# Spreading a row factor by two DMAs instead of TensorE transposes, in a graph attention kernel

## The edit

From batch 2 on, `g_row` is not made by TensorE. SyncE writes `g_col` to a row of 1024 values in DRAM, in natural order, which is 1024 separate elements of 4 bytes; it waits until that write has landed, and loads the row to all 128 partitions of a new tile `g_wide` (512 KB). ScalarE copies `g_wide` to `g_row` once the last edge-weight tile of the batch before is made, between its marks of chunks 2 and 3. On SyncE's queue both DMAs, with their waits, stand ahead of that turn's load of `x`, its adjacency loads and its store. The factors of batches 0 and 1 are still spread by TensorE. The two instructions of `exp_of_negative_part` become two functions in the same order.

```diff
...
 AX = mybir.AxisListType
 
 
-def graph_attention_kernel(nc, x, adj, adj_turned, params, out):
+def graph_attention_kernel(nc, x, adj, adj_turned, params, g_rows, out):
     BATCHES, P, TILES, D = x.shape
     N = TILES * P
     HT = TILES // 2
...
     FILLS = 5
     DRAINS = 4
     LAST = BATCHES - 1
+    SPREAD = 2
     STREAMED = TILES - 2
     LAST_STREAMED = HT
     LAST_GROUPS = ((0, 3), (3, 6), (6, 7), (7, 8))
...
         b_col = sb("b_col", [P, TILES])
         q_col = sb("q_col", [P, 2, TILES])
         g_col = sb("g_col", [P, TILES])
+        g_wide = sb("g_wide", [P, N])
         tiny_row = sb("tiny_row", [P, 2, NW])
         num = sb("num", [P, TILES, NW])
         rden = sb("rden", [P, TILES])
...
         sjmax_ready, m_ready = sem("sjmax_ready"), sem("m_ready")
         factors_ready, b_ready = sem("factors_ready"), sem("b_ready")
         g_filled, v_ready = sem("g_filled"), sem("v_ready")
+        g_written, g_spread = sem("g_written"), sem("g_spread")
         g_head_filled, head_weighted = sem("g_head_filled"), sem("head_weighted")
         head_marked, adj_head_loaded = sem("head_marked"), sem("adj_head_loaded")
         edges_ready, weighted, weights_read = sem("edges_ready"), sem("weighted"), sem("weights_read")
...
                 wait(sp, edges_ready, CHUNKS * (n - 2) + c + 1)
                 sp.dma_start(adj_cols[:, slot], adj_turned[n, :, 2 * c:2 * c + 2]).then_inc(adj_loaded[slot], 16)
 
+            def spread_factor(n):
+                sp.wait_ge(factors_ready, n + 1)
+                sp.dma_start(g_rows[n].rearrange("o (t p) -> p (o t)", p=P), g_col[:, :],
+                             allow_slow_non_contiguous=True).then_inc(g_written, 16)
+                sp.wait_ge(g_written, 16 * (n - SPREAD + 1))
+                sp.wait_ge(g_filled, n)
+                sp.dma_start(g_wide[:, :], g_rows[n].to_broadcast([P, N])).then_inc(g_spread, 16)
+
             def store(n):
                 sp.wait_ge(res_ready, n + 1)
                 sp.dma_start(out[n], tiles(res[:, :])).then_inc(stored, 16)
...
             for c in range(CHUNKS):
                 load_adj(1, c)
             for n in range(BATCHES):
+                if SPREAD <= n + 1 < BATCHES:
+                    spread_factor(n + 1)
                 if n + 3 < BATCHES:
                     load_x(n + 3)
                 if n + 2 < BATCHES:
...
 
             def exp_factors(n):
                 act.wait_ge(wh_ready, n + 1)
+                wait(act, g_written, 16 * (n - SPREAD))
                 nc.scalar.activation(g_col[:, :], wh[:, n % 2, :, 0], ACT.Exp, scale=FACTOR)
                 nc.scalar.activation(q_col[:, n % 2], wh[:, n % 2, :, 1], ACT.Exp, scale=-FACTOR
                                      ).then_inc(factors_ready, 1)
...
             def exp_shifted(n):
                 act.wait_ge(m_ready, n + 1)
                 nc.scalar.activation(b_col[:, :], wh[:, n % 2, :, 1], ACT.Exp, bias=minus_m[:, 0:1]).then_inc(b_ready, 1)
+
+            def copy_factor(n):
+                act.wait_ge(g_spread, 16 * (n - SPREAD + 1))
+                act.wait_ge(weighted, TILES * n)
+                nc.scalar.activation(g_row[:, :], g_wide[:, :], ACT.Copy).then_inc(g_filled, 1)
 
             def mark_edges(n, c):
                 slot = CHUNKS * (n % 2) + c
...
                 nc.scalar.activation(edges[:, 2 * c:2 * c + 2], adj_cols[:, slot], ACT.Relu,
                                      scale=LARGE).then_inc(edges_ready, 1)
 
-            def exp_of_negative_part(n):
+            def negative_part(n):
                 act.wait_ge(y_ready, n + 1)
                 nc.scalar.activation(ey[:, :], y[:, :], ACT.Relu, scale=-1.0).then_inc(neg_ready, 1)
+
+            def exp_of_negative_part(n):
                 act.wait_ge(neg_ready, n + 1)
                 nc.scalar.activation(ey[:, :], ey[:, :], ACT.Exp, scale=-1.0).then_inc(ey_ready, 1)
 
...
                             drain_wh(n + 1, i)
                         exp_factors(n + 1)
                 if n > 0:
+                    negative_part(n - 1)
+                if n > 0:
                     exp_of_negative_part(n - 1)
                 if n < LAST:
                     exp_shifted(n + 1)
                     drain_sum(n + 1)
                     mark_edges(n + 1, 2)
+                    if n + 1 >= SPREAD:
+                        copy_factor(n + 1)
                     mark_edges(n + 1, 3)
             for k, (t0, t1) in enumerate(LAST_GROUPS):
                 cols = slice(t0 * D, t1 * D)
...
                 if n == 0:
                     fill_m(n + 1)
                 sum_source(n, 5)
-                fill_g(n + 1)
+                if n + 1 < SPREAD:
+                    fill_g(n + 1)
                 finish_tiles(n)
             pe.wait_ge(smax_ready, 1)
             nc.tensor.transpose(prep[0][:, 0:P], smax_all[:, 0:1].to_broadcast([P, P]), ident[:, :]
...
         value = np.ascontiguousarray(value)
         arrays[f"in_{name}"] = value
         args.append(nc.dram_tensor(f"in_{name}", value.shape, mybir.dt.from_np(value.dtype), kind="ExternalInput").ap())
+    args.append(nc.dram_tensor("g_rows", (batches, 1, nodes), FP32, kind="Internal").ap())
     args.append(nc.dram_tensor("out", rows.shape, FP32, kind="ExternalOutput").ap())
     graph_attention_kernel(nc, *args)
     r = run_bass_kernel_spmd(nc, [arrays], core_ids=[0])
```

## What the kernel has to compute

```python
h = jnp.maximum(_layernorm(x, axis=-1), 0.0)          # x: 8 x 1024 x 128, fp32
Wh = jnp.einsum('bni,oi->bno', h, W)
si = Wh @ a1
sj = Wh @ a2
e = jax.nn.leaky_relu(si[:, :, None] + sj[:, None, :], negative_slope=ALPHA)
attention = jnp.where(adj > 0, e, NEG_INF)            # adj: 8 x 1024 x 1024, int32
attention = jax.nn.softmax(attention, axis=-1)
h_prime = jnp.einsum('bij,bjo->bio', attention, Wh)
return x + jax.nn.elu(h_prime)
```

## Where the time went without the edit

| What | Value |
|---|---|
| Median of 3 runs | 165.16 us (164.92 to 165.16) |
| The profiled execution's own time | 165.9 us |
| Its span | 164.0 us |
| TensorE matmul busy | 154.4 us (94%) |
| VectorE busy | 138.2 us (84%) |
| ScalarE busy | 108.2 us (66%) |
| Mean granted TensorE clock | 0.985 |
| DMA | 42.32 MB, mean 258 GB/s |

### Profiler output for the unedited kernel

One profiled execution on the slowest core, in us unless ns is written; L12 is line 12 of the kernel. 1 busy time (PEld: TensorE's weight loads), 2 busy tenths in 40 slices (PEclk: granted clock), 3 DMA queues, 4 the chain that ended last, 5 costly groups with the idle time before them and its releaser, 6 DMA issues.

```text
span 164.0 us, 3386 instructions
## 1 busy us (share of the span) xinstructions
PE 154.4 (94%) x1349; PEld 152.9 (93%) x1349; DVE 138.2 (84%) x253; ACT 108.2 (66%) x158; POOL 60.7 (37%) x43
## 2 busy tenths in 40 slices
PE   7989999999999999999999999999999999999900
PEld 7979999999999999999999999999999999999900
DVE  1849978999989988999889988999889448997880
ACT  3189869869958499449948598549949866050350
POOL 2435030453462606371453516280454026312220
PEclk9999999999999999999999999999999999999985
DMA  5999999999999994499709992599311000300321
GB/s 164 316 412 425 425 422 416 418 418 420 428 412 367 421 420 184 143 401 420 318 6 342 416 418 110 178 402 424 152 56 76 0 0 2 132 0 0 134 93 41
DMA packets 7794, 42.32 MB, mean 258 GB/s; under 512 B 864, under 2 KB 1504, under 8 KB 3808
## 3 DMA queue, kind: packets, MB, share of 16 engines
q1 hardware_dynamic: 7776, 42.08, 64.5%
HBM read 37.88 MB, written 4.19 MB: 257 GB/s over the span
## 4 chain that ended last, share of the span: by engine, by line
PE 91%; DVE 4%; ACT 2%; issue 1%; DVEq 0%
PE acc L717 67%; PE prep L693 8%; PE prep L682 4%; PE acc L757 4%; PE g_row L709 4%; DVE xn L609 1%; PE prep L700 1%; DVE num L589 1%; DVE hT L595 1%; PE prep L702 1%; DVE y L602 1%; ACT y L397 1%; PE prep L717 1%; ACT wh L315 1%; DVE rden L593 0%
## 5 line engine op out<-in xcount | busy, mean ns | idle before, releaser
L717 PE MATMUL acc<-v,weights 128*128 128x129 f32 x1008 | 118.6, 275 | 0.0
L717 PEld LDWEIGHTS acc<-v,weights 128*128 128x128 f32 x1008 | 115.4, 192 | 0.5 <-issue 0.2
L481 DVE SCALAR_TENSOR_TENSOR weights<-g_row,q_col,edges 128x1024 f32<-128x1024 f32 x63 | 78.1, 1273 | 4.1 <-PE g_row L709 4.0
L338 ACT ACTIVATE edges<-adj_cols 128x2048 bf16<-128x2048 int32 x31 | 59.0, 1907 | 24.4 <-DVE weights L481 22.4
L248 POOL TENSOR_TENSOR v<-wh,b_col 128x1032 f32<-128x1032 f32 (+2 forms) x9 | 15.4, 1720 | 40.4 <-ACT b_col L332 40.4
L254 POOL TENSOR_TENSOR y<-num,rden 128x1024 f32<-128x1024 f32 x7 | 13.3, 1896 | 23.6 <-DVE rden L505 23.6
L260 POOL TENSOR_TENSOR res<-ey,xs 128x1024 f32<-128x1024 f32 x7 | 16.5, 2356 | 14.0 <-DVE ey L509 14.0
L243 POOL TENSOR_TENSOR rstd<-var,neg_half 128x8 f32<-128x8 f32 (+1 forms) x9 | 13.5, 1503 | 14.6 <-DVE var L443 14.2
L454 DVE SCALAR_TENSOR_TENSOR xn<-xs,stats,rstd 128x128 f32<-128x128 f32 x64 | 18.0, 340 | 0.3 <-POOL rstd L243 0.3
L693 PE MATMUL prep<-w_all,hT 128*128 128x130 f32 x128 | 15.9, 276 | 0.1
L693 PEld LDWEIGHTS prep<-w_all,hT 128*128 128x128 f32 x128 | 15.0, 191 | 0.4 <-ACT hT L300 0.3
(11 more groups left out here) (52 smaller groups left out, 78.8 us busy)
## 6 DMA issues: line engine op xcount, KB each, us to landing
adj_cols<-in_adj_turned SPq DMA_DIRECT2D x31, 1024.0 KB, 13.0
xs<-in_x SPq DMA_DIRECT2D x7, 512.0 KB, 5.8
out<-res SPq DMA_DIRECT2D x7, 512.0 KB, 3.0
adj_cols<-in_adj_turned SPq DMA_DIRECT2D x2, 512.0 KB, 6.6
xs<-in_x SPq DMA_DIRECT2D x2, 256.0 KB, 2.9
out<-xn SPq DMA_DIRECT2D x2, 192.0 KB, 3.1
w_all<-in_params SPq DMA_DIRECT2D x1, 129.0 KB, 3.7
out<-xn SPq DMA_DIRECT2D x2, 64.0 KB, 3.8
```

What stands on the lines that cost most here:

```text
L338: nc.scalar.activation(edges[:, 2 * c:2 * c + 2], adj_cols[:, slot], ACT.Relu, scale=LARGE).then_inc(edges_ready, 1)
L481: nc.vector.scalar_tensor_tensor(weights[:, jt], g_row[:, :], q_col[:, n % 2, jt:jt + 1], edges[:, jt], ALU.max, ALU.min).then_inc(weighte ...
L717: return nc.tensor.matmul(bank_of(i, n), weights[:, jt, i * P:(i + 1) * P], v[:, n % 2, jt], start=jt == 0 and (i % 3 == 0 or alone), stop ...
```

## Expected

TensorE was taken to bound the kernel; instead of falling by 0.87 us, a turn grows by about 1 us over some five turns, part of the transposes given back at the ends: +4.5 us, 169.7 us, range 160.5 to 178 us.

## Measured

The kernel now needs 37.5% more time.

The changed kernel takes 226.88 us (226.58 to 227.72, 4 runs) against 165.07 us (164.92 to 165.16, 4 runs) for the kernel before: a ratio of 1.375, 95% interval 1.371 to 1.379. It is 61.8 us slower. The profiled execution spans 224.6 us, against 164.0 us.

The account below looks back on a forecast made before the run.

Parts of the forecast that it names:

- two loops through the write: Per turn, factors to row to next factors, 19.1 us, and adjacency loads waiting for the write, 19.3 us, against TensorE's 17.3 us.
- The saving: On TensorE, six batches lose eight transposes of 0.87 us each, so at most 5.2 us go.
- The write, put at 4 to 7 us: SyncE's write of 1024 single factors, 64 per engine, estimated from a load's fixed part up; likeliest 5.5 us.
- The broadcast, put at 3.5 us: The 512 KB load spreading the factors, estimated from a 256 KB load that landed in 2.9 us on a quiet queue.
- From the row to the next factors: After the copy: 1.4 us for the first weight tile, then 7.6 us from TensorE's sums to ready factors.
- The row loop: Per turn: 7.6 us to the factors, write 5.5, broadcast 3.5, copy about 1.1, first weight tile 1.4; 19.1 us.
- The adjacency loop: Adjacency loads wait for the write; the first chunk lands at 20.1 us, then marks and drains: about 19.3 us per turn.
- The number of turns: Growth of about 1 us per turn over some five turns, part of the removed transposes given back at the ends: +4.5 us.
- The strongest way to the other side: Write lands within 4 us, both loops stay near 17.3 to 17.6 us, kernel about 161.5 us; chance of faster 0.28.

## Looking back

### Why the prediction was wrong

The forecast was 169.7 us, slower by 4.5 us, in a range of 160.5 to 178 us; measured were 226.88 us. The direction was right, and so was the mechanism in the main: two loops through the write that compete with TensorE. The write, the broadcast and the way from the row to the next factors were all put too small.

**The main cause.** The kernel is 61.8 us slower because the write of 1,024 elements of 4 bytes side by side lands 8.9 us after its issue, in a loop that runs once per batch for six batches, and is followed by a broadcast load of 6.3 us. With the same factors written in another order, as 128 runs of 32 bytes, the write landed in 1.4 us in its middle turns (3.35 us at most) and the kernel took 174.1 us: 52.8 of the 61.8 us go with the way the row is written (in a middle turn 7.5 us of write and 2.0 us of broadcast). The other 8.9 us stay, because the loop was still longer, 18.4 to 22.5 us, than the 18.16 us that a turn took before.

- **The saving (right).** Six times eight transposes of 0.87 us left TensorE's stream. Nothing of it reached the end, since TensorE then sat idle 51.6 us before its sums.
- **The write, put at 4 to 7 us, likeliest 5.5 us (the step that failed).** It took 8.8 to 9.1 us. The estimate started from the fixed part of a load and added for the number of elements that each DMA engine moves. The trace shows all packets moved between 0.9 and 1.6 us after the issue, and the landing 7.3 us later. The page "DMA: Bandwidth & Descriptors" of the Trainium skill, section "Anatomy of one DMA — SWDGE (gpsimd) path", says of another issuing path that most of a DMA's fixed cost of about 2 us is the wait for the target memory's write receipt; the trace agrees in where the time lies, and differs in its size here. What makes it long is that the elements lie side by side. Written 64 bytes apart, the same 1,024 landed in 2.6 to 3.4 us and the kernel took 176.8 us; written 16 bytes apart 3.0 to 4.1 us and 179.6 us; with only 512 of them, but side by side, 9.2 to 10.5 us and 224.5 us. (In these three the broadcast read a row of `x` instead; with the runs of 32 bytes it read the row that had been written.) The same page's "Specifications" say that under 512 bytes a DMA engine does a read-modify-write. All the pieces written here, of 4 or 32 bytes, are under it, and these writes landed between 1.4 and 10.5 us, so being under 512 bytes does not set the time here. That updates of one small piece of memory wait for one another would fit these runs, but is argued and not seen, and it does not explain why the same write took 12 us when the loads were issued ahead of it; the trace has no view of the memory.
- **The broadcast, put at 3.5 us (too small).** It took 6.1 to 6.3 us with the load of x and the adjacency loads issued right behind it, and 4.9 us in the last batch, where neither follows. With the write shortened it took 3.6 to 5.3 us with those loads behind it, so they are not all of it. Nor is it the long write alone: with 512 elements side by side and a write of 9.2 to 9.6 us ahead of it, it took 3.9 to 6.6 us. The rest stays open.
- **From the row to the next factors, put at 1.4 + 7.6 = 9.0 us (too small, and along the wrong path).** It took 11.8 us. The estimate let TensorE begin to sum 1.4 us after VectorE's first tile and counted the 7.6 us from the start of the sums. But the next factors also wait for VectorE and ScalarE: a mark of edges may only run when VectorE has made four tiles, and the drains of the products stand behind that mark on ScalarE. In the kernel before:

```profile
65.29 2.48 DVE L481 SCALAR_TENSOR_TENSOR weights<-g_row,q_col,edges 128x1024 f32<-128x1024 f32 x2 [0.65 <-PE g_row L709]
...
73.82 1.91 ACT L338 ACTIVATE edges<-adj_cols 128x2048 bf16<-128x2048 int32 x1 [2.37 <-DVE weights L481]
75.64 1.14 ACT L315 ACTIVATE wh<-prep 128x390 f32<-128x390 f32 x3
```

  The factors were done at 77.13 us there, 11.84 us after the first tile. So this length did not grow: it was there before, hidden because the factors were not needed before TensorE's transposes at 82.5 us, and it is 11.8 us again in the changed kernel. With the row written as runs of 32 bytes it was 11.81 us with TensorE at its full clock, so there it is not the sums that set it. TensorE's part was nevertheless late too: it also waits for the copy of each accumulator bank, the sums begin 3.1 us after the first tile instead of 1.4 us, and in the turn from 85.55 us a group of 32 matmuls took 5.5 us instead of 3.7 us, at a granted clock of 0.70.
- **The row loop in sum.** 8.9 + 6.3 + 1.0 + 11.8 us make the measured 28.1 us (but for rounding), where 5.5 + 3.5 + 1.1 + 9.0 us had made 19.1 us. Of the 9 us between them the write has 3.4, the broadcast 2.8 and the way from the row to the next factors 2.8. With the write alone put right, the estimate would have been 22.5 us.
- **The adjacency loop, put at 19.3 us (right that it exists, too small).** With the row made by TensorE as before, and only the DMAs and their waits left in place, the kernel took 213.0 us, with turns of 25.8 to 28.6 us. So alone it slows the kernel by 47.8 us. With the loads issued ahead of the write this loop was gone, and the row loop still made turns of about 30.7 us and a kernel of 242.0 us, since the write then took 12 us. Taking away the row loop alone gave back 13.9 of the 61.8 us and taking away the adjacency loop alone none; shortening the write, which both share, gave back 52.8 us.
- **The number of turns.** The sum took five, part of them given back at the ends. All six grew, by 9.8 us on average (58.8 us), and the end by 1.6 us.
- **The strongest way to the other side** was a write of 4 us or less, with a kernel at 161.5 us. That was tried in effect: with a write of 1.4 us the kernel took 174.1 us. The loop's other 17.1 us (4.3 + 1.0 + 11.8) left 0.2 us for the write inside TensorE's own 17.3 us, and 1.1 us inside the old turn of 18.16 us; the shortest write measured took 1.4 us.

### What to carry to other kernels

A DMA that others wait for costs its time to landing, and bytes or packets do not tell it: here 4 KB took 8.9 us, in which 3.7 MB move at 420 GB/s. Before taking work off the busiest engine, write down the loop that the replacement closes, with everything that was hidden while its first step was early (here 11.8 us from the first tile to the next factors, which the trace of the kernel before shows), and see whether it fits into the engine's shortened turn. And where one queue issues in order, a wait in it holds up every transfer behind it, so one slow DMA can make a second loop; look for what the two share before undoing either.

### What the runs showed of the hardware

- Single elements of 4 bytes side by side in DRAM: 8.8 to 9.1 us from issue to landing for 1,024, 9.2 to 10.5 us for 512, while 1,024 of them 16 or 64 bytes apart took 3.0 to 4.1 us and 2.6 to 3.4 us. The DMA engines were busy with the 1,024 for only about 0.7 us side by side and 64 bytes apart, and 0.8 us 16 bytes apart.
- The same write varied with what surrounded it: 12.0 to 12.5 us in the middle turns when the turn's loads were issued ahead of it, with almost nothing in flight beside it, and 9.6 to 12.3 us with the row made by TensorE, in some turns with loads still in flight at its start. No run explains this.
- TensorE's granted clock fell after TensorE had waited 8 to 10 us for the late row. Two stretches of sums after such waits, and the full clock between them, in the kernel after (busy times, then clock, DMA share, GB/s):

```profile
88.60:94.00 5.40, 5.36 (x33) 5.16 (x34) 5.33 (x11) 3.28 (x6) 3.09 (x2) 0.70 1.01 426
97.30:106.40 9.10, 9.10 (x84) 9.10 (x84) 5.05 (x11) 4.29 (x6) 4.27 (x2) 1.00 0.05 1
...
116.70:123.50 6.80, 6.74 (x34) 6.54 (x35) 6.73 (x13) 4.55 (x7) 3.54 (x2) 0.57 1.00 419
```

  At 0.57 the 32 matmuls from 116.76 us took 6.8 us, where those at 0.70 took 5.5 us; the turn with it took 28.8 us against 28.1 us of its neighbour, in which TensorE was not on the chain. So the clock is a small part of the loss, about 0.7 us in that turn.
